# Mix matrices handed over by v head in a gated delta-rule kernel

## The edit

`beta_out` runs over v heads instead of halves of the rows, so that v head 0 is scaled whole, and signalled on its own, before v head 1. Store and load are cut by v head with semaphores of their own. For key head 0 SyncE takes store and load of v head 0 first, then those of v head 1. `FIRST_SPLIT` goes from 18 to 20: VectorE does rows 19 to 1 of v head 1's first recurrence instead of rows 17 to 1, GpSimd those rows of v head 0 alone.

```diff
-        FIRST_SPLIT = 18
+        FIRST_SPLIT = 20
...
+            def store_half(kk, v):
+                sp.wait_ge((mix_half, mix_ready)[v], kk + 1)
+                sp.dma_start(mix_d[kk, :, v].rearrange("b s t -> b (s t)"),
+                             solve[:, X0 + v * T * T:X0 + (v + 1) * T * T]).then_inc((st_mix, st_mix_second)[v], 16)
+            def load_half(kk, v, q0, q1, loaded):
+                src = mix_d[kk].rearrange("(q b) v s t -> b v s q t", b=QB)
+                sp.wait_ge((st_mix, st_mix_second)[v], (kk + 1) * 16)
+                for b in range(QB):
+                    sp.dma_start(mixT[32 * b:32 * b + 32, v, q0:q1, 32 * b:32 * b + 32],
+                                 src[b, v, :, q0:q1]).then_inc(loaded, 16)
             def store_mix(kk):
-                sp.wait_ge(mix_ready, kk + 1)
-                sp.dma_start(mix_d[kk].rearrange("b v s t -> b (v s t)"),
-                             solve[:, X0:X0 + NV * T * T]).then_inc(st_mix, 16)
+                for v in range(NV):
+                    store_half(kk, v)
...
-            store_mix(0)
+            sp.wait_ge(zero_mix, 1)
+            store_half(0, 0)
+            load_half(0, 0, 0, NQUAD - QC, ld_mix)
+            store_half(0, 1)
+            load_half(0, 1, 0, NQUAD - QC, ld_mix_second)
             load_betas(1)
-            sp.wait_ge(zero_mix, 1)
-            load_mix_parts(0)
+            load_mix(0, NQUAD - QC, NQUAD, (ld_mix_end, ld_mix_end))
...
-                def beta_out(h):
+                def beta_out(v):
                     after()
-                    if split_at and h == 0:
+                    if split_at and v == 1:
                         pool.wait_ge(dve_steps, 2 * (split_at - 1))
-                    r, c, w = region(h)
-                    ins = pool.tensor_tensor(mix[:, :, r, c], mix[:, :, r, c],
-                                             beta_out_scale[:, :, r].unsqueeze(3).broadcast_to([P, NV, TH, w]), ALU.mult)
-                    if h == 1:
-                        ins.then_inc(mix_ready, 1)
-                    else:
-                        link(ins)
+                    for h in range(2):
+                        r, c, w = region(h)
+                        ins = pool.tensor_tensor(mix[:, v, r, c], mix[:, v, r, c],
+                                                 beta_out_scale[:, v, r].unsqueeze(2).broadcast_to([P, TH, w]), ALU.mult)
+                        if (v, h) == (0, 1):
+                            ins.then_inc(mix_half, 1)
+                        if (v, h) == (1, 0):
+                            link(ins)
+                        if (v, h) == (1, 1):
+                            ins.then_inc(mix_ready, 1)
...
                         pool.wait_ge(st_mix, kk_ * 16)
+                        pool.wait_ge(st_mix_second, kk_ * 16)
```

More of the change, by code:

```diff
@@ L199, in build_program @@
         norms_set, root_ln, root_set = map(sem, ("norms_set", "root_ln", "root_set"))
+        st_mix_second, mix_half = map(sem, ("st_mix_second", "mix_half"))
         waits_stood = sem("waits_stood")
@@ L363, in load_prods @@
                              prods_d[kk].rearrange("b t w -> b (t w)")).then_inc(ld_prods, 16)
+            def store_half(kk, v):
[8 more added lines that the diff above has]
+                                 src[b, v, :, q0:q1]).then_inc(loaded, 16)
             def store_mix(kk):
-                sp.wait_ge(mix_ready, kk + 1)
-                sp.dma_start(mix_d[kk].rearrange("b v s t -> b (v s t)"),
-                             solve[:, X0:X0 + NV * T * T]).then_inc(st_mix, 16)
+                for v in range(NV):
+                    store_half(kk, v)
             def load_mix(kk, q0, q1, loaded):
-                src = mix_d[kk].rearrange("(q b) v s t -> b v s q t", b=QB)
                 for v in range(NV):
-                    for b in range(QB):
-                        sp.dma_start(mixT[32 * b:32 * b + 32, v, q0:q1, 32 * b:32 * b + 32],
-                                     src[b, v, :, q0:q1]).then_inc(loaded[v], 16)
+                    load_half(kk, v, q0, q1, loaded[v])
             def load_mix_parts(kk):
-                sp.wait_ge(st_mix, (kk + 1) * 16)
                 if kk:
@@ L617, in solve_parts @@
                         + [lambda r=r: step(r) for r in range(T - 1, 0, -1)]
-                        + [lambda h=h: beta_out(h) for h in range(2)])
+                        + [lambda v=v: beta_out(v) for v in range(NV)])
             def subtract_decays(kk):
```

## The program it belongs to

```python
def step(state, inp):
    q_t, k_t, v_t, b_t, d_t = inp
    state = state * d_t[..., None, None]
    Sk = jnp.einsum('bhi,bhij->bhj', k_t, state)
    delta = (v_t - Sk) * b_t[..., None]
    state = state + jnp.einsum('bhi,bhj->bhij', k_t, delta)
    o = jnp.einsum('bhi,bhij->bhj', q_t, state)
    return (state, o)
state, o = jax.lax.scan(step, state0, (tm(q), tm(kk), tm(v), tm(beta), tm(decay)))
...
y = o * jax.nn.silu(zz)
y = y * jax.lax.rsqrt(jnp.mean(y * y, axis=-1, keepdims=True) + 1e-06) * norm_w
out = jnp.einsum('btv,ov->bto', y.reshape(B, T, VDIM), W_out)
```

## The kernel as it stood

| | before |
|---|---|
| median of three runs | 2447.49 us (2445.65 to 2448.99) |
| profiled execution | 2445.37 us |
| its span | 2443.6 us |
| TensorE busy | 2359.7 us (97%) |
| VectorE busy | 1905.7 us (78%) |
| GpSimd busy | 1771.4 us (72%) |
| ScalarE busy | 1413.9 us (58%) |
| mean granted TensorE clock | 0.989 of full speed |

### Its profile

The page is one execution under the profiler, slowest core; times in us unless marked ns, Lnnn a source line. Parts: engine busy times, 40 slices in busy tenths (PEclk is TensorE's granted clock), DMA queues, the critical chain, the costliest instruction groups (busy, mean ns, idle before and its releaser), DMA issues.

```text
span 2443.6 us, 70820 instructions
## 1 busy us (share of the span) xinstructions
PE 2359.7 (97%) x29120; PEld 2045.0 (84%) x29120; DVE 1905.7 (78%) x3291; ACT 1413.9 (58%) x2649; POOL 1771.4 (72%) x1696
## 2 busy tenths in 40 slices
PE   7749999999999999999999999999999999899999
PEld 6538888888888888888888888888888888788888
DVE  4777888889888989898989898989898788632221
ACT  4846666666666666666666666666665554323232
POOL 2488988998787878787878888888888862332222
PEclk9889999999999999999999999999999999999999
DMA  4221202121212121211111121212121111000000
GB/s 126 64 66 31 67 25 66 27 65 27 65 27 63 26 64 28 60 31 55 37 51 41 50 42 50 42 50 41 46 39 46 29 36 64 1 9 17 9 17 18
DMA packets 238914, 105.02 MB, mean 43 GB/s; under 512 B 218129, under 2 KB 227089, under 8 KB 234129
## 3 DMA queue, kind: packets, MB, share of 16 engines
q1 hardware_dynamic: 170880, 83.13, 12.5%
q10 hardware_dynamic: 67584, 17.05, 3.0%
q0 software_dynamic: 144, 0.52, 0.1%
HBM read 61.08 MB, written 39.58 MB: 41 GB/s over the span
## 4 chain that ended last, share of the span: by engine, by line
PE 93%; POOL 2%; issue 2%; ACT 1%; DVE 1%; DMA 1%; SPq 0%; POOLq 0%; ACTq 0%; DVEq 0%
PE psW L888 15%; PE psA L755 15%; PE psB L755 15%; PE psS L755 12%; PE psO L878 11%; PE psT L858 5%; PE psW L960 4%; PE psR L869 3%; PE psR L803 2%; PE psA L960 2%; PE psB L960 2%; PE psR L960 2%; PE psS L960 2%; PE psR L809 1%; POOL solve L289 1%
## 5 line engine op out<-in xcount | busy, mean ns | idle before, releaser
L1417 DVE SCALAR_TENSOR_TENSOR conv<-psA,taps_v,conv 128x496 f32<-128x496 f32 (+2 forms) x768 | 546.6, 712 | 11.2 <-ACT conv L1175 0.7
L1453 DVE SCALAR_TENSOR_TENSOR acc<-psW,rstd,acc 128x256 f32<-128x256 f32 x1024 | 424.1, 476 | 119.7 <-PE psW L888 73.2
L289 POOL TENSOR_TENSOR solve<-solve,step_tmp 128x62 f32<-128x62 f32 (+17 forms) x496 | 443.2, 894 | 38.9
L1417 DVE SCALAR_TENSOR_TENSOR conv_half<-psS,taps_qk,conv_half 128x496 f32<-128x496 f32 (+2 forms) x648 | 460.9, 711 | 8.3 <-ACT conv_half L1183 0.6
L287 POOL TENSOR_TENSOR step_tmp<-solve 128x62 f32<-128x62 f32 (+17 forms) x496 | 411.7, 830 | 32.0
L888 PE MATMUL psW<-wo_hi,y_halves 128*128 128x256 f32 x2048 | 399.5, 292 | 3.6 <-DVE acc L1453 3.6
L649 POOL TENSOR_TENSOR rstd<-ms,half 128x8 f32<-128x8 f32 x128 | 209.5, 1637 | 231.3 <-ACT ms L1210 231.3
L888 PEld LDWEIGHTS psW<-wo_hi,y_halves 128*128 128x128 f32 x2048 | 316.4, 190 | 4.2 <-DVE acc L1453 4.1
L878 PE MATMUL psO<-mixbuf,vtok 128*128 128x128 f32 x2048 | 285.7, 283 | 27.0 <-issue 25.0
L878 PEld LDWEIGHTS psO<-mixbuf,vtok 128*128 128x128 f32 x2048 | 256.0, 192 | 46.3 <-issue 30.9
L888 PE MATMUL psW<-wo_lo,y_halves 128*128 128x256 f32 x1024 | 290.5, 284 | 0.0
(11 more groups left out here) (283 smaller groups left out, 5545.7 us busy)
## 6 DMA issues: line engine op xcount, KB each, us to landing
prods_d<-rows ACTq DMA_DIRECT2D x128, 130.0 KB, 2.7
solve<-prods_d SPq DMA_DIRECT2D x16, 1040.0 KB, 4.8
mix_d<-solve SPq DMA_DIRECT2D x16, 1024.0 KB, 3.9
mixbuf<-mix_d SPq DMA_DIRECT2D x128, 112.0 KB, 2.9
wvz_in<-in_w_vz SPq DMA_DIRECT2D x16, 516.0 KB, 3.9
wqk_in<-in_w_qk SPq DMA_DIRECT2D x16, 260.0 KB, 3.2
acc<-in_x SPq DMA_DIRECT2D x8, 512.0 KB, 7.1
wo_in<-in_w_o SPq DMA_DIRECT2D x16, 256.0 KB, 4.2
```

Source lines behind the costliest of these rows:

```text
L289: lambda: eng.tensor_tensor(rows_, rows_, tmp, ALU.subtract))
L1417: return dve.scalar_tensor_tensor(d, s, w[:, TAPS - 1 - j:TAPS - j], d, ALU.mult, ALU.add)
L1453: last = dve.scalar_tensor_tensor(acc[:, quad + q, :], psWv[:, q, :], rstd[:, u // NV % 2, par, q:q + 1], acc[:, quad + q, :], ALU.mult, A ...
```

## Timing with the edit

Run time stayed within half a per cent, down by 0.27%.

The changed kernel takes 2439.89 us (median of 16 runs, 2436.28 to 2444.82), beside 2447.28 us for the kernel before (16 runs, 2443.38 to 2449.43). The two medians are 7.4 us apart; the ratio of the two kernels is 0.9973, 95% interval 0.9966 to 0.9980, which is 6.6 us less, between 4.9 and 8.3. The predicted time was 2441.7 us, a gain of 5.8 us.

A forecast was written before the change was run, and what follows sets the result against it. TensorE, idle before slot 0's first mix product, was held by GpSimd's chain: savings of 1.9, 2.1 and 1.5 us made 5.5, plus 0.4 for the store, giving 2441.7 us, range 2439.4 to 2445.0 us.

The forecast's parts named there:

- TensorE's standstill is what an earlier start takes away: Before slot 0's first mix product TensorE stands still 24.33 us; an earlier start should reach the end almost whole.
- The moved rows save GpSimd 1.9 us: Key head 0's recurrence, rows 19 and 18: four GpSimd operations fall from 1.13 to about 0.65 us, saving 1.9 us.
- The wait for VectorE goes, 2.1 us: After GpSimd's first recurrence: slot 0 no longer waits for VectorE's share, saving 2.1 us.
- Half the scaling is worth 1.5 us: Key head 0's scaling on GpSimd: only half lies ahead of the first store, saving 1.5 us.
- The half store is worth 0.4 us: Key head 0's first store: half may land up to 1 us sooner; 0.4 us added to the gain.
- VectorE ends v head 1 2.9 us later: First recurrence: two more rows, four operations of about 0.7 us, end VectorE's share near 175 us instead of 172.05.
- V head 1's matrices just reach slot 1: After v head 1's scaling, store and loads: matrix at about 185 us, slot 1 wants it near 186 us.
- the taps of a convolution: VectorE's work after its rows: 2.9 us later, yet finished before slot 0's product is done.
- The later key heads are hidden: From the second key head on: two more scaling operations and one more store per key head, hidden behind TensorE.
- the way to a slower kernel: Second store queues behind first loads; fifteen later key heads lose about 0.3 us each: some 2451 us; slower chance 0.04.

## Looking back

### Why the prediction was right, and which sizes were off

**The main cause.** TensorE starts the attention's slots earlier, because the matrices of v head 0 of the first key head no longer wait for v head 1. From GpSimd's first recurrence operation to TensorE's first mix product the trace shows 65.35 us before and 58.86 us after, 6.49 us less, and the kernel became 6.6 us faster (ratio 0.9973, 0.9966 to 0.9980). With the first store made to wait for both v heads again, and all else as changed, that stretch was back at 64.60 us and the kernel took 2443.31 us beside 2445.38 us (ratio 0.9992, 0.9983 to 1.0001).

**TensorE's standstill is what an earlier start takes away: right.** It stood still for 24.33 us before the first mix product and for 16.27 us after the change, with the same busy time (2359.7 and 2359.5 us). Of these 8.06 us the earlier start is 6.49; the other 1.57 is that TensorE ended its work ahead of the standstill later, 42.59 us after GpSimd's first recurrence operation instead of 41.02. In six profiles this point lay between 41.0 and 43.1 us and did not follow the change. From the first mix product to the end of the span it was 2259.7 us before and 2258.2 after, 2258.2 to 2261.1 us over the six profiles, so the earlier start reached the end, as far as this spread lets one see.

**The moved rows save GpSimd 1.9 us: right.** Its recurrence took 51.53 us before and 49.56 us after. They count only together with the other part: with the moved rows alone GpSimd waited 5.10 us for VectorE instead of 2.13 us, and the ratio was 1.0009 (1.0000 to 1.0018). With the handing over by v head alone the kernel was 4.4 us faster (0.9982, 0.9973 to 0.9991). That the rows add to this is read from the stretch, 60.19 us without them and 58.86 with them; the intervals of the two ratios overlap.

**The wait for VectorE goes, 2.1 us: right.** It fell from 2.13 to 0.09 us.

**Half the scaling is worth 1.5 us: a little too much.** From the scaling's start to the store's issue it fell from 3.07 to 1.88 us, 1.19 us less. Half the elements took more than half of the 3.04 us: v head 0's 1.80 us, while VectorE was still at its rows, and v head 1's 1.62 us, when VectorE was done with them.

**The half store is worth 0.4 us: the term that was mis-sized.** From the store's issue to the first load's issue, 4.00 us with 1024 KB became 2.57 us with 512 KB, 1.43 us less. The prediction had allowed up to 1 us and booked 0.4, with no row behind either number. Its sum for the earlier start came to 5.9 us, and the trace shows 6.49: the store gave 1.03 us more than booked, while the scaling gave 0.31 and the loads 0.14 less. So the number is as close as it is in part because misses of opposite sign met. In the kernel before, a 32 KB load followed the store at once, which now comes behind the loads; no run takes this apart from the size. The medians over all key heads, 3.9 us to landing with 1024 KB and 2.7 with 512 KB, speak for the size, since from the second key head on that load follows the stores in both kernels.

**VectorE ends v head 1 2.9 us later: too much.** Its share took 17.66 us before and 19.59 us after, 1.93 us more. The step that failed is the pricing of two rows by the durations of rows in the kernel before. With the moved rows alone VectorE's share took 18.59 us, 0.93 us more; with the handing over by v head alone 18.47 us, 0.81 us more, although it did no more rows. The last section says why. The miss cost nothing, as it left slot 1 more room.

**V head 1's matrices just reach slot 1: right, with more room.** Their loads were issued from 180.72 us, slot 1's product began at 187.43 us, and the trace shows no wait before it. By the 4.76 us that v head 0's loads took to their product they were there near 185.5 us, an estimate, so some 2 us to spare where the prediction saw 1. VectorE's next operations, which it starts after its rows (the taps of a convolution), were also done in time, as predicted: they ended at 180.20 us, and VectorE then waited 1.40 us for slot 0's product.

**The later key heads are hidden: right.** With the new handing over in key heads 1 to 15 alone the ratio was 1.0000 (0.9991 to 1.0009), so one half of the way to a slower kernel, some 0.3 us lost in each of them, did not come about. (Fifteen times 0.3 us on 2447.49 us is 2452 us, not the 2451 us given for it.) The other half, the second store queued behind the first loads, did not either: from that store's issue to its first load's issue it was 2.73 us, beside 2.57 us for v head 0. It can happen: with the handing over by v head alone the second store was issued right behind those loads and took 3.69 us, and slot 1 still showed no wait.

### What to carry to other kernels

Where the first consumer of a result needs only half of it, give that half its own signal, store and load: the gain is the wait for the other half, plus a part of the work and of the transfer that lie between (here 1.19 of 3.07 us and 1.43 of 4.00 us, both less than half). Look for such places at a fill of the pipeline, where the bounding engine stands still; the same cut in the steady state was worth nothing that could be measured here (ratio 1.0000, 0.9991 to 1.0009). Work moved to a helper engine paid here only where the consumer did not wait for the helper: the same two rows lengthened the chain by 1.14 us with that wait and shortened it by 1.33 us without.

### What the hardware showed that was not expected

VectorE's recurrence operations stretched as soon as GpSimd scaled v head 0. Timelines of the changed kernel, GpSimd's two scaling operations and VectorE's operations around them:

```profile
170.31 1.11 POOL L595 TENSOR_TENSOR solve<-solve,gk 128x512 f32<-128x512 f32 x1
171.38 0.73 POOL L595 TENSOR_TENSOR solve<-solve,gk 128x256 f32<-128x256 f32 x1
...
169.75 0.38 DVE L290 TENSOR_TENSOR solve<-solve,step_tmp 128x207 f32<-128x207 f32 x1
170.16 0.36 DVE L288 TENSOR_TENSOR step_tmp<-solve 128x192 f32<-128x192 f32 x1
170.55 1.08 DVE L290 TENSOR_TENSOR solve<-solve,step_tmp 128x192 f32<-128x192 f32 x1
171.67 0.64 DVE L288 TENSOR_TENSOR step_tmp<-solve 128x175 f32<-128x175 f32 x1
172.34 0.34 DVE L290 TENSOR_TENSOR solve<-solve,step_tmp 128x175 f32<-128x175 f32 x1
```

The subtraction of 192 columns took 1.08 us, where one of 207 columns just before took 0.38, and it ended (171.63 us) soon after GpSimd's first scaling operation (171.42 us). The one after it took 0.64 us and ended (172.31 us) soon after GpSimd's second (172.11 us); then the durations were 0.34 us again. With the moved rows alone, where GpSimd waits for VectorE at this point instead of scaling, the same two operations took 0.36 and 0.34 us:

```profile
171.08 0.36 DVE L289 TENSOR_TENSOR solve<-solve,step_tmp 128x192 f32<-128x192 f32 x1
171.47 0.34 DVE L287 TENSOR_TENSOR step_tmp<-solve 128x175 f32<-128x175 f32 x1
```

So GpSimd's scaling is what stretched them. Together the two lost about 1 us, which is what 1.93 us has over 0.93 us. With the handing over by v head alone the scaling met two shorter operations (1.03 and 0.57 us, where 0.30 and 0.27 us are usual), and VectorE's share, 18.47 us, was 1.03 us longer than in the kernel in which only the later key heads hand over by v head (17.44 us, with the same rows). The Trainium skill, page "SBUF — State Buffer", section "SBUF: two separate sides", says that a VectorE operation with both inputs in SBUF and a GpSimd operation that reads SBUF exclude each other for the length of an instruction on a port pair that they share. The trace agrees in the order: both VectorE operations ended only after GpSimd's, 0.2 us after. A full wait up to GpSimd's end would have left them some 0.35 us instead, and the profile's spans of GpSimd are rough.

The same shows in the recurrence itself. VectorE's product of 256 columns took 0.78 us in the kernel before, with GpSimd at a row of 247 columns. In the changed kernel, where GpSimd is four rows further when VectorE comes to it, at 207 columns, it took 0.70 us:

```profile
155.38 0.73 POOL L289 TENSOR_TENSOR solve<-solve,step_tmp 128x247 f32<-128x247 f32 x1
...
155.61 0.78 DVE L287 TENSOR_TENSOR step_tmp<-solve 128x256 f32<-128x256 f32 x1
```

```profile
160.97 0.65 POOL L290 TENSOR_TENSOR solve<-solve,step_tmp 128x207 f32<-128x207 f32 x1
...
161.21 0.70 DVE L288 TENSOR_TENSOR step_tmp<-solve 128x256 f32<-128x256 f32 x1
```

So VectorE's rows got cheaper as GpSimd's operations beside them got shorter, and two more rows cost 0.93 us net (1.15 us against the 17.44 us above) instead of the 2.9 us that their own durations make. That GpSimd's length sets VectorE's in the recurrence is read from these rows; no run took GpSimd's rows away to show it.

After the standstill TensorE ran at half its clock, 1.2 GHz (granted clock 0.50), for a while. Stretches of the kernel before and of the changed one, in that order (us, busy time and instructions of each engine, granted clock, DMA share, GB/s):

```profile
183.90:189.60 5.70, 5.70 (x18) 4.83 (x19) 1.73 (x3) 2.15 (x4) 5.54 (x3) 0.50 0.56 86
```

```profile
179.50:184.40 4.90, 4.88 (x16) 4.22 (x17) 2.09 (x3) 1.95 (x4) 4.50 (x9) 0.50 0.61 128
```

The slow stretch was 0.8 us shorter after a standstill of 16.27 us than after one of 24.33 us, which by half the speed is worth 0.4 us, an estimate: what slot 1 gained over slot 0 (7.91 instead of 8.33 us apart). The runs do not tie this to the length of the standstill: in the four experiments the two products were 7.67, 8.26, 8.42 and 8.03 us apart after standstills of 17.12, 22.66, 21.89 and 25.27 us, so the longest standstill did not have the longest distance.
